# The skip term D x of a Mamba-2 layer: from a VectorE addition to a TensorE accumulation with a diagonal table

**Profile.** One profiled execution on the slowest core, in us unless ns is written; L12 is line 12 of the kernel. 1 busy time (PEld: TensorE's weight loads), 2 busy tenths in 40 slices (PEclk: granted clock), 3 DMA queues, 4 the chain that ended last, 5 costly groups with the idle time before them and its releaser, 6 DMA issues. The chain is left out here.

```text
span 5400.7 us, 96783 instructions
## 1 busy us (share of the span) xinstructions
PE 4143.5 (77%) x29723; PEld 2657.6 (49%) x29724; DVE 3395.7 (63%) x9279; ACT 2374.2 (44%) x7030; POOL 1514.7 (28%) x1411
## 2 busy tenths in 40 slices
PE   5999993233332118994999999999978799999787
PEld 2444443223332116773555555555548455555576
DVE  5777768878787657884222333334445599999843
ACT  2555554455455436771111344421100477777532
POOL 4555531111111104441771000036621022222200
PEclk9999995555556558996999999999975799999855
DMA  3555553444544425763542333335543233333331
GB/s 112 193 192 189 188 174 87 89 96 93 94 100 95 95 64 185 220 192 97 156 129 76 89 92 91 90 100 150 140 120 117 84 111 113 110 110 110 113 92 59
DMA packets 658375, 648.76 MB, mean 120 GB/s; under 512 B 134268, under 2 KB 602560, under 8 KB 656064
## 3 DMA queue, kind: packets, MB, share of 16 engines
q1 hardware_dynamic: 621248, 569.83, 36.8%
q0 software_dynamic: 36864, 75.55, 5.0%
HBM read 346.54 MB, written 286.06 MB: 117 GB/s over the span
## 5 line engine op out<-in xcount | busy, mean ns | idle before, releaser
L810 PE MATMUL p_bank<-ttt_hist,p_mkc 4*8 4x64 f32 (+14 forms) x11520 | 346.8, 286 | 766.2 <-DMA ttt_hist<-p_gout 737.6
L810 PEld LDWEIGHTS p_bank<-ttt_hist,p_mkc 4*8 4x8 f32 (+14 forms) x11520 | 334.1, 112 | 779.2 <-DMA ttt_hist<-p_gout 692.9
L1709 DVE TENSOR_TENSOR p_hid<-p_sil,p_bank 128x512 f32<-128x512 f32 x192 | 132.0, 687 | 588.4 <-PE p_bank L1806 556.4
L1650 POOL DMA_INDIRECT ttt_hist<-s_ys,moe_idx x256 | 244.7, 956 | 855.9 <-DMA s_ys<-ttt_hist 698.9
L1661 ACT ACTIVATE p_sil<-p_bank 128x512 f32<-128x512 f32 x192 | 114.6, 597 | 743.1 <-PE p_bank L1797 743.1
L752 POOL TENSOR_TENSOR p_rstd<-p_varb,p_half 128x3 f32<-128x3 f32 x128 | 155.0, 1211 | 1011.3 <-ACT p_varb L765 1011.3
L2250 POOL TENSOR_TENSOR p_rs<-p_ms,p_half 128x1 f32<-128x1 f32 x128 | 231.7, 1810 | 632.9 <-DVE p_ms L2412 632.9
L2374 DVE SCALAR_TENSOR_TENSOR p_u<-p_pad,p_cw,p_u 128x512 f32<-128x512 f32 x480 | 347.5, 747 | 14.0 <-ACT p_u L2271 10.5
L1772 DVE COPY ttt_hist<-p_bank 128x384 f32<-128x384 f32 x136 | 75.9, 558 | 383.2 <-PE p_bank L1823 383.2
L1806 PEld LDWEIGHTS p_bank<-p_wdn,p_hid 128*128 128x128 f32 x1536 | 244.4, 189 | 142.5 <-issue 120.5
L1806 PE MATMUL p_bank<-p_wdn,p_hid 128*128 128x192 f32 x1536 | 299.9, 339 | 0.0
(11 more groups left out here) (417 smaller groups left out, 11310.0 us busy)
## 6 DMA issues: line engine op xcount, KB each, us to landing
p_row<-s_da SPq DMA_DIRECT2D x128, 384.0 KB, 3.5
p_h<-s_h SPq DMA_DIRECT2D x96, 384.0 KB, 3.7
s_h<-p_h SPq DMA_DIRECT2D x96, 384.0 KB, 2.9
s_xs<-p_zeros SPq DMA_DIRECT2D x16, 1632.0 KB, 13.4
ttt_hist<-s_xs SPq DMA_DIRECT2D x136, 192.0 KB, 2.4
s_ys<-ttt_hist SPq DMA_DIRECT2D x136, 192.0 KB, 2.0
s_zc<-p_zc SPq DMA_DIRECT2D x128, 192.0 KB, 1.9
s_qz<-p_qz SPq DMA_DIRECT2D x128, 192.0 KB, 2.0
```

The source lines that it names most:

```text
L810: last = nc.tensor.matmul(bk[o + kk // 2][32 * r:32 * r + C2, col:col + HD], mkc[0:k, q, b, at:at + C2], hist[0:k, q * CB + b, h * HD:(h + ...
L1650: nc.gpsimd.indirect_dma_start(out=found[i % 2][:, (2 * x + k) * GB + j, :], out_offset=None, in_=s.ys, in_offset=at(k, b)).then_inc(fetch ...
```

**Old kernel.**

| quantity | value |
|---|---|
| time, median of 3 runs | 5424.69 us (5423.35 to 5425.28) |
| profiled execution, its own time | 5402.51 us |
| profiled execution, span | 5400.7 us |
| TensorE (PE) busy, whole span | 4143.5 us, 77% |
| VectorE (DVE) busy, whole span | 3395.7 us, 63% |
| ScalarE (ACT) busy, whole span | 2374.2 us, 44% |
| mean granted TensorE clock, whole span | 0.829 of full speed |
| skip additions (L2401) | from 4284.2 us to 5101.3 us of the span |

**Reference program.**

```python
z, xBC, dt = jnp.split(zxbcdt, [D_INNER, D_INNER + CONV_DIM], axis=-1)
...
xBC = jax.nn.silu(jnp.transpose(xc, (0, 2, 1)) + conv_b)
x, B, C = jnp.split(xBC, [D_INNER, D_INNER + NGROUPS * D_STATE], axis=-1)
...
def step(h, inp):
    dA_t, dt_t, x_t, B_t, C_t = inp
    h = h * dA_t[..., None, None] + (dt_t[..., None] * x_t)[..., None] * B_t[:, None, None, :]
    y = jnp.einsum('bhpn,bn->bhp', h, C_t)
    return (h, y)
...
y = jnp.moveaxis(ys, 0, 1) + x * D[None, None, :, None]
y = y.reshape(b, l, D_INNER)
y = y * jax.nn.silu(z)
y = y * jax.lax.rsqrt(jnp.mean(y * y, axis=-1, keepdims=True) + EPS) * norm_w
return jnp.einsum('bld,ed->ble', y, out_proj_w)
```

**Patch.** TensorE gets a table `through` with, for each of three blocks of 128 channels, a diagonal matrix that holds D. `products` first writes D x into the bank with this table, over all 128 partitions, and the two heads of the block accumulate onto it. The tile `skip`, its scaled copies on ScalarE and the addition on VectorE are gone; VectorE multiplies the bank by the gate directly. What waited for the addition (`y_added`) waits for the product with the gate (`y_ready`).

```diff
-        xbc, skip, gz = sb("xbc", [128, 2, NCT, GB, T]), sb("skip", [128, 2, NZ, GB, T]), sb("gz", [128, 2, NZ, GB, T])
+        xbc, gz = sb("xbc", [128, 2, NCT, GB, T]), sb("gz", [128, 2, NZ, GB, T])
+        through = sb("through", [128, NZ, 128])
...
-            def past(w, k):
-
-                if not w.here:
-                    return
-                act.wait_ge(chan_ready, NCT * w.g + k + 1 + CREDIT)
-                after(act, y_added, (w.g - 1) * GB)
-                nc.scalar.activation(skip[:, w.p, k, :, :], xbc[:, w.p, k, :, :], ACT.Copy, scale=dd[:, k:k + 1]).then_inc(skip_ready, 1)
...
-                past(new, 0)
-                past(new, 1)
...
-                past(new, 2)
...
+            for k in range(NZ):
+                last = nc.vector.tensor_scalar(through[:, k, :], ident[:, :], dd[:, k:k + 1], None, ALU.mult)
+            last.then_inc(tuned, 1)
...
                 dve.wait_ge(y_done, b.n + 1 + CREDIT)
-                dve.wait_ge(skip_ready, NZ * b.g + NZ + CREDIT)
                 after(dve, out_done, b.n - 1)
                 after(dve, sq_ready, b.n - 1)
-                nc.vector.tensor_tensor(y[:, b.p, :, :], y_bk[:, 0:DI].rearrange("p (k t) -> p k t", k=NZ), of(skip), ALU.add).then_inc(y_added, 1)
-                dve.wait_ge(y_added, b.n + 1 + CREDIT)
                 dve.wait_ge(z_ready, NZ * b.g + NZ + CREDIT)
-                nc.vector.tensor_tensor(y[:, b.p, :, :], y[:, b.p, :, :], of(gz), ALU.mult).then_inc(y_ready, 1)
+                nc.vector.tensor_tensor(y[:, b.p, :, :], y_bk[:, 0:DI].rearrange("p (k t) -> p k t", k=NZ), of(gz), ALU.mult).then_inc(y_ready, 1)
...
-                after(pe, y_added, b.n)
+                after(pe, y_ready, b.n)
                 for h_ in range(NH):
                     lo, k = h_ % 2 * HP, h_ // 2
-                    last = nc.tensor.matmul(y_bk[lo:lo + HP, k * T:(k + 1) * T], xd[:, b.p, h_, :], mm[:, b.p, h_, :], start=True, stop=True)
+                    if lo == 0:
+                        nc.tensor.matmul(y_bk[:, k * T:(k + 1) * T], through[:, k, :], xbc[:, b.gp, k, b.j, :], start=True, stop=False)
+                    last = nc.tensor.matmul(y_bk[lo:lo + HP, k * T:(k + 1) * T], xd[:, b.p, h_, :], mm[:, b.p, h_, :], start=False, stop=True)
                 last.then_inc(y_done, 1)
...
-                after(pe, y_added, b.n - 1)
+                after(pe, y_ready, b.n - 1)
```

More of the change, by code:

```diff
@@ L2143, in mamba @@
         row_in = [sem(f"row_in_{j}") for j in range(GB)]
-        pair_done, taken, tapped, chan_ready, skip_ready, z_ready = (
-            sem("pair_done"), sem("taken"), sem("tapped"), sem("chan_ready"), sem("skip_ready"), sem("z_ready"))
+        pair_done, taken, tapped, chan_ready, z_ready = sem("pair_done"), sem("taken"), sem("tapped"), sem("chan_ready"), sem("z_ready")
         x_flipped, cb_done, x_ready, dec_ready, mm_ready = sem("x_flipped"), sem("cb_done"), sem("x_ready"), sem("dec_ready"), sem("mm_ready")
-        y_done, y_added, y_ready, sq_ready, ss_done, out_done = (
-            sem("y_done"), sem("y_added"), sem("y_ready"), sem("sq_ready"), sem("ss_done"), sem("out_done"))
+        y_done, y_ready, sq_ready, ss_done, out_done = (
+            sem("y_done"), sem("y_ready"), sem("sq_ready"), sem("ss_done"), sem("out_done"))
         ms_ready, rstd_ready, h_ready = sem("ms_ready"), sem("rstd_ready"), sem("h_ready")
@@ L2258, in _ @@
             nc.scalar.activation(g1[:, :], g1[:, :], ACT.Tanh, scale=0.5).then_inc(gate_tanh, 1)
-            act.wait_ge(tuned, 4 + CREDIT)
+            act.wait_ge(tuned, 5 + CREDIT)
             spread = lambda bank: bank[:, :].rearrange("p (b t) -> p b t", b=GB)
@@ L2353, in _ @@
             nc.vector.tensor_copy(eye[:, :, :], ident[:, :].unsqueeze(1).to_broadcast([T, NH, T])).then_inc(tuned, 1)
+            for k in range(NZ):
+                last = nc.vector.tensor_scalar(through[:, k, :], ident[:, :], dd[:, k:k + 1], None, ALU.mult)
+            last.then_inc(tuned, 1)
             dve.wait_ge(gate_tanh, 1 + CREDIT)
             nc.vector.tensor_scalar(g1[:, :], g1[:, :], 0.5, 0.5, ALU.mult, ALU.add).then_inc(tuned, 1)
-            dve.wait_ge(tuned, 3 + CREDIT)
+            dve.wait_ge(tuned, 4 + CREDIT)
             nc.vector.scalar_tensor_tensor(out=wo[:, :, :], in0=wo[:, :, :], scalar=g1[:, :], in1=nw[:, :].unsqueeze(2).to_broadcast([128, NZ, D]),
                                            op0=ALU.mult, op1=ALU.mult).then_inc(tuned, 1)
-            dve.wait_ge(tuned, 4 + CREDIT)
+            dve.wait_ge(tuned, 5 + CREDIT)
             flat = lambda v: v.rearrange("t h p -> t (h p)")
@@ L2444, in _ @@
             pe.wait_ge(weights_in, 16 * (2 + NCT + NZ + NH) + CREDIT)
-            pe.wait_ge(tuned, 4 + CREDIT)
+            pe.wait_ge(tuned, 5 + CREDIT)
             at_z = lambda k: 128 * k
```

**After the run.** Slower: a run takes 2.1% more time than it did.

The kernel after takes 5531.71 us (median of 6 runs, 5522.41 to 5539.35), beside 5420.10 us for the kernel before in the same comparison: a ratio of 1.0208, 95% interval 1.0189 to 1.0227. The direction was forecast; the size was not: 111.6 us more where 74 were predicted, and the time lies above the range of 5468 to 5528 us.

The account below looks back on a forecast made before the run. TensorE was to set the pace after the change, with VectorE waiting: 0.51 to 0.71 us more in each of 128 batches, 65 to 91 us. Taking 0.58 us, or 74 us, it predicted 5498 us, range 5468 to 5528 us.

Parts of the forecast that it names:

- VectorE sets the pace before, TensorE stands close behind: State-space stage before the change: of 810 us VectorE is busy 802 and TensorE 783; one batch takes 6.43 us.
- Without anything given in return at most 0.16 us a batch could be gained: Addition (0.53 us a batch) off VectorE, nothing added to TensorE: at most 0.16 us a batch gained, TensorE then limiting.
- TensorE's floor: TensorE's least time for one batch in the state-space stage, from head products to the next batch's: 6.27 us.
- The pace before: Time per batch before the change, first to last skip addition, 817.1 us over 127 intervals: 6.43 us, set by VectorE.
- the cheap price: Six added TensorE passes a batch cost what the six of the sum of squares do: 0.67 us.
- Interleaved, they cost 0.87 us: Full-width products between each two heads break the seeming overlap of the head products: estimated 0.87 us a batch in all.
- TensorE's period becomes 6.94 to 7.14 us: TensorE's time per batch after the change, with VectorE waiting: 0.51 to 0.71 us more in each of 128 batches.
- the dear case: Upper end for the added TensorE passes: 0.87 us a batch, a period of 7.14 us, 0.71 us more.
- The added passes might hide in the gaps between the heads: Rival: TensorE stays at 6.27 us a batch, 20 us less, 5404 us; chance of faster by over 0.2%: 0.05.

**Why the direction was right and the size wrong.**

**The main cause.** The change made the kernel 2.1% slower (ratio 1.0208, 1.0189 to 1.0227; 5531.71 us against 5420.10 us) because it put the skip term on TensorE, where the six added passes need at least 0.66 us a batch and 0.41 us (6.54 - 6.13) were to spare, and because it interleaved the full-width table products that write D x (weights 128x128) with half-width head products (weights 128x64). The length of the stage, from the first to the last product with the gate (in the kernel before, from the first to the last skip addition), gives the account:

| kernel | us | step |
|---|---|---|
| before | 817.1 | |
| addition and scaled copies gone, no table products (leaves out D x) | 762.9 | -54.2 |
| the six table passes in one block ahead of the heads (D x overwritten) | 845.5 | +82.6 |
| the same passes interleaved with the heads: the change | 930.5 | +85.0 |

The sum is +113.4 us. In each batch (steady part) the pace went from 6.54 us before, set by VectorE, to 7.49 us, set by TensorE. Removing the work alone helped (5357.06 us, ratio 0.9898). The six passes, in a block, cost 6.79 - 6.13 = 0.66 us a batch and ate that gain and 28 us more. The order then added 7.49 - 6.79 = 0.70 us a batch, slightly the larger part. The control without any added work agrees: with the three transposes of the kernel before put between its pairs of heads, a batch took TensorE 6.73 us, against 6.13 us for the same passes in unbroken order (measured in the kernel without the table products), and the kernel was slower than before by a ratio of 1.0067 (1.0041 to 1.0093). And with the table products split into twelve half-width passes, interleaved and accumulated as in the change, the kernel took 5439.63 us: twice the passes, no added change of width, 6.78 us a batch.

The Trainium skill, TensorEngine Tiling (Array Packing), Key Properties, says that a change of the tiling mode, not just of the tile, drains TensorE. The traces agree in the cost: four more changes a batch cost 0.60 to 0.70 us, some 0.13 us of which is the lost turn-taking of the halves. Where table products follow heads, the next weight load also stands still for 0.17 us in the records. That it is a drain isn't shown by a run.

**Step by step.**

- *VectorE sets the pace before, TensorE stands close behind.* Right. Before, VectorE was busy for 802.05 of 810 us and TensorE for 783.37. After the change VectorE waited for the head products in 125 of 128 batches and was busy for 752.22 of 910 us.
- *Without anything given in return at most 0.16 us a batch could be gained, because TensorE's floor is 6.27 us.* Wrong in size: without the table products the stage gained 54.2 us, 0.43 us a batch. The floor, the time TensorE needs when nothing holds it up, is 6.13 us. The 6.27 us came from a batch in which the trace named no wait but "issue"; yet its head products began 4619.93 - 4619.52 = 0.41 us after the product of B and C (L2502), against 4613.66 - 4613.35 = 0.31 us one batch earlier in the same trace. In the code that product waits for VectorE's product of the decays with B C (`mm`, L2390), which here ended at 4618.44 + 0.95 = 4619.39 us, 0.13 us ahead of it. In the next batch the record names this wait. So the batch was probably still held by VectorE; the lines are below. The pace before was also taken as 6.43 us, the mean over the stage. In the steady part it was (4629.09 - 4602.92)/4 = 6.54 us, from one decay scan on VectorE to that of four batches later; the mean is lower since the last batches have less work beside them (the last four intervals are 3.0 to 4.3 us).

The lines of the trace before that show the delay of the product of B and C:

```profile
4613.35 0.38 PE L2502 MATMUL p_bank<-p_xbc 128*128 128x128 f32 x2
4618.44 0.95 DVE L2390 TENSOR_TENSOR p_mm<-p_dec,p_bank 128x768 f32<-128x768 f32 x1
4619.52 0.48 PE L2502 MATMUL p_bank<-p_xbc 128*128 128x128 f32 x2
4626.06 0.49 PE L2502 MATMUL p_bank<-p_xbc 128*128 128x128 f32 x2 [0.15 <-DVE p_mm L2390]
```

The decay scans of the timeline of before that give the 6.54 us (start, us, engine, line):

```profile
4602.92 1.75 DVE L2382 TENSOR_TENSOR_SCAN p_dec<-p_row,p_eye 128x768 f32<-128x768 f32 x1
4608.99 1.75 DVE L2382 TENSOR_TENSOR_SCAN p_dec<-p_row,p_eye 128x768 f32<-128x768 f32 x1
...
4629.09 1.75 DVE L2382 TENSOR_TENSOR_SCAN p_dec<-p_row,p_eye 128x768 f32<-128x768 f32 x1
```

One interval is 6.07 us, the four together 26.17 us: a single interval tells little where the convolution's taps differ from batch to batch.

- *The six added passes cost 0.67 us at the cheap price, read from the six passes of the sum of squares.* Right in number: 0.66 us with the table products in one block. The sum of squares streams one column and a table product 128, a difference the prediction didn't weigh; it made none here.
- *Interleaved, they cost 0.87 us, because the overlap of the heads is broken.* This is the step that failed. They cost 7.49 - 6.13 = 1.36 us. The estimate counted only the lost overlap, 0.20 us that no row was given for. With the three heads of the lower half run before the three of the upper half, the batch rose from 6.13 to 6.40 us, which puts the lost overlap at some 0.13 us of the 0.70 us; the price of the changes between full and half width, some 0.57 us, was missing altogether. The trace before held a hint: the six full-width passes of the sum of squares take 0.67 us, 0.11 us each, but the two of the product of B and C, ahead of half-width heads, take 4613.66 - 4613.35 = 0.31 us and not 0.22 us.
- *TensorE's period becomes 6.94 to 7.14 us, 0.51 to 0.71 us more.* It became 7.49 us, 0.95 us above the 6.54 us. The difference from the dear case, 0.24 us, is the price (+0.49), less the floor (-0.14) and the pace (-0.11) that were off the other way. These two hid half of the miss by luck.
- *The added passes might hide in the gaps between the heads.* They didn't in any of the three arrangements tried: even as half-width passes they cost 6.78 - 6.13 = 0.65 us a batch.

**What to carry to other kernels.**

Moving an addition from VectorE to TensorE pays only if TensorE's own stretch has room: price it by the distance of the two engines' paces in the steady part, taken over whole cycles of the schedule, not by a mean over the stage. When products of full and of half width go to the same engine, keep each kind together; here six passes cost 0.66 us a batch in a block and 1.36 us in between. If they have to alternate, cutting the full-width product into halves can be cheaper though it doubles the passes (5439.63 us against 5531.71 us here). Neither was enough to make this change pay: the best kernel here that computes the whole sum is still slower than the kernel before by a ratio of 1.0045 (1.0032 to 1.0057).

**What was not expected of the hardware.**

- A change between weights of 128 and of 64 columns costs TensorE about 0.12 to 0.14 us at a granted clock of 1.00 (estimate from 0.60 and 0.70 us for four such changes, less 0.13 us of lost overlap). In the records most of it isn't idle time: TensorE counts as busy for 910.00 of 910 us.
- Half-width fp32 passes over 128 columns that take turns between the halves of the partitions follow each other by 0.055 us (four in 0.22 us), full-width ones by 0.11 us (two in 0.22 us), so that D x in twelve half-width passes costs what it does in six of full width. The Trainium skill, TensorE: Matmul & The Clock Gate, LDWEIGHTS (loading the stationary operand), gives P/1.2 ns for a load of P columns, an estimate of 107 and 53 ns. The spacing in these traces agrees when the halves take turns. At full width the length of the stream doesn't set it, up to 128 columns: the six passes of the sum of squares stream one column and take 4704.17 - 4703.48 = 0.69 us, as closely spaced as those with 128; at half width no run tells the load and the stream apart. Run one half after the other, the same twelve passes took 4706.58 - 4705.50 = 1.08 us up to the next full-width product instead of 0.81 us.
- Accumulating onto a region that the product just ahead has written showed no cost of its own: interleaved and accumulated in half width 843.5 us of stage, in a block of full width without accumulation 845.5 us. The two kernels differ in more than that, so a small cost isn't ruled out.
